# The expert stage worked by whole experts instead of by chunks of 128 rows

## What was changed

A unit of work is now an expert, not a chunk. Its gate (and its up) results for both chunks lie side by side in one PSUM bank, and are signalled once. g1 and u1, whose bias differs between the chunks, stay two operations of 256 columns; u3, th, gu3 and act become one of 512 columns each. Buffers are twice as wide, still two places. Six experts (12 chunks) are woven into the steps, at 32, 34, 36, 38, 40 and 42. The late pieces move with them: o2T and y2 both stand at expert 6 (on TensorE y2 comes after expert 2's down matmuls), xn3 at 8, the router at 9, cwT at 11, bias at 12. The matmuls, their shapes and their number stay.

```diff
@@
-        chunk_at = {**{FFN_FROM + n: n for n in range(NC * AHEAD)}, **{40: 8, 41: 9, 43: 10}}
-        LATE = {11: ("o2T", 1), 12: ("y2", 1), 15: ("xn3", 1), 19: ("router", 1), 23: ("cwT", 1), 25: ("bias", 1)}
+        expert_at = {FFN_FROM + 2 * m: m for m in range(6)}
+        LATE = {6: ("o2T", 1), 8: ("xn3", 1), 9: ("router", 1), 11: ("cwT", 1), 12: ("bias", 1)}
+        LATE_Y2, ROUTER_EXPERT = 6, 9
...
@@ GpSimd
-        def gate_times_up(pool, n):
+        def gate_times_up(pool, m):
-            pool.wait_ge(g1_ready, n + 1)
-            pool.wait_ge(u3_ready, n + 1)
+            pool.wait_ge(g1_ready, NC * (m + 1))
+            pool.wait_ge(u3_ready, m + 1)
...
+            nc.gpsimd.tensor_tensor(gu3[:, m % 2, :], g1[:, m % 2, :], u3[:, m % 2, :], ALU.mult).then_inc(gu3_ready, 1)
@@ ScalarE
-            def expert_half(n):
+            def expert_half(m):
+                at = 4 * (m % NE) + NC
+                act.wait_ge(u_ps, m + 1)
...
+                if m >= 2:
+                    act.wait_ge(u3_ready, m - 1)
+                for c in range(NC):
+                    nc.scalar.activation(u1[:, m % 2, c * S:(c + 1) * S], ps[:, 2 + m % 2, c * S:(c + 1) * S], ACT.Identity,
+                                         bias=bup[:, at + c:at + c + 1]).then_inc(u1_ready, 1)
+                act.wait_ge(g1_ready, NC * (m + 1))
+                if m >= 2:
+                    act.wait_ge(act_ready, m - 1)
+                nc.scalar.activation(th[:, m % 2, :], g1[:, m % 2, :], ACT.Tanh, scale=0.5 * 1.702).then_inc(th_ready, 1)
@@ VectorE
-            def expert_half(n):
+            def expert_half(m):
+                at = c2["gub"][0] + 4 * (m % NE)
+                dve.wait_ge(g_ps, m + 1)
+                for c in range(NC):
+                    nc.vector.tensor_scalar(g1[:, m % 2, c * S:(c + 1) * S], ps[:, m % 2, c * S:(c + 1) * S], w2[:, at + c:at + c + 1], 7.0,
+                                            ALU.add, ALU.min).then_inc(g1_ready, 1)
+                dve.wait_ge(u1_ready, NC * (m + 1))
+
+                nc.vector.tensor_scalar(u3[:, m % 2, :], u1[:, m % 2, :], -6.0, 8.0, ALU.max, ALU.min).then_inc(u3_ready, 1)
+                if m >= 1:
+                    activate(m - 1)
...
+                nc.vector.scalar_tensor_tensor(act_sb[:, m % AHEAD, :, :], th[:, m % 2, :].rearrange("p (c t) -> p c t", c=NC), 1.0,
+                                               gu3[:, m % 2, :].rearrange("p (c t) -> p c t", c=NC), ALU.add, ALU.mult).then_inc(act_ready, 1)
...
+            for m in range(EXPERTS_IN_STEPS, NX):
+                if m in LATE and m != LATE_Y2:
+                    single(*LATE[m])
+                if m == LATE_Y2:
+                    single("y2", 1)
+                expert(m)
+                if m == LATE_Y2:
+                    normalise(2, x2, tiles_of(1), 6)
+                if m == ROUTER_EXPERT:
+                    top_two(1)
@@ TensorE
-            def up(n):
+            def up(m):
...
+                if m >= 2:
+                    pe.wait_ge(g1_ready, NC * (m - 1))
...
+                for c in range(NC):
+                    last = mm(ps[:, m % 2, c * S:(c + 1) * S], gu_sb[:, e, c * P:(c + 1) * P], xnT[:, 2, b * S:(b + 1) * S], start=True, stop=True)
+                last.then_inc(g_ps, 1)
+                if m >= 2:
+                    pe.wait_ge(u1_ready, NC * (m - 1))
+                for c in range(NC):
+                    last = mm(ps[:, 2 + m % 2, c * S:(c + 1) * S], gu_sb[:, e, FI + c * P:FI + (c + 1) * P], xnT[:, 2, b * S:(b + 1) * S],
+                              start=True, stop=True)
+                last.then_inc(u_ps, 1)
...
-            def chunk(n):
+            def expert(m):
+                if m >= AHEAD:
+                    down(m - AHEAD)
+                if m == LATE_Y2:
+                    single("y2", 1)
+                up(m)
```

More of the change, by code:

```diff
@@ L147, in build @@
         spare = big
-        g1, th, u1, u3, gu3 = (spare[:, 2 * S * k:2 * S * (k + 1)].rearrange("p (n t) -> p n t", n=2) for k in range(5))
-        act_sb = spare[:, 10 * S:10 * S + AHEAD * NC * S].rearrange("p (n c t) -> p n c t", n=AHEAD, c=NC)
+        g1, th, u1, u3, gu3 = (spare[:, 2 * NC * S * k:2 * NC * S * (k + 1)].rearrange("p (n t) -> p n t", n=2) for k in range(5))
+        act_sb = spare[:, 10 * NC * S:10 * NC * S + AHEAD * NC * S].rearrange("p (n c t) -> p n c t", n=AHEAD, c=NC)
         qres = spare[:, H1 * T + 2 * H1 * STRIP[1]:H1 * T + 2 * H1 * STRIP[1] + T]
@@ L220, in uses_at @@
             return out + ([BACKGROUND[g]] if g in BACKGROUND else [])
-        chunk_at = {**{FFN_FROM + n: n for n in range(NC * AHEAD)}, **{40: 8, 41: 9, 43: 10}}
-        CHUNKS_IN_STEPS = len(chunk_at)
-        LATE = {11: ("o2T", 1), 12: ("y2", 1), 15: ("xn3", 1), 19: ("router", 1), 23: ("cwT", 1), 25: ("bias", 1)}
-        Y2_CHUNK, ROUTER_CHUNK = (n for n in sorted(LATE) if LATE[n][0] in ("y2", "router"))
+        expert_at = {FFN_FROM + 2 * m: m for m in range(6)}
+        EXPERTS_IN_STEPS = len(expert_at)
+        LATE = {6: ("o2T", 1), 8: ("xn3", 1), 9: ("router", 1), 11: ("cwT", 1), 12: ("bias", 1)}
+        LATE_Y2, ROUTER_EXPERT = 6, 9
         USES = ([("q1", 0), ("o1", 0), ("y1", 0), ("q1", 1), ("o1", 1), ("y1", 1), ("v1", 1), ("xn2", 0), ("q2", 0), ("o1", 2), ("y1", 2)]
-                + [u for g in range(LAST + 1) for u in uses_at(g)] + [LATE[n] for n in sorted(LATE)])
+                + [u for g in range(LAST + 1) for u in uses_at(g)] + [u for m in sorted(LATE) for u in [LATE[m]] + ([("y2", 1)] if m == LATE_Y2 else [])])
         use = {u: k for k, u in enumerate(USES)}
@@ L300, in split_max @@
             nc.gpsimd.tensor_tensor(nmq[:, k, :, :, 2, :], nmr[:, :, :, :], nmq[:, k, :, :, 1, :], ALU.subtract).then_inc(nmq_ready, 1)
-        def gate_times_up(pool, n):
-            pool.wait_ge(g1_ready, n + 1)
-            pool.wait_ge(u3_ready, n + 1)
-            if n >= 2:
-                pool.wait_ge(act_ready, n - 1)
-            nc.gpsimd.tensor_tensor(gu3[:, n % 2, :], g1[:, n % 2, :], u3[:, n % 2, :], ALU.mult).then_inc(gu3_ready, 1)
+        def gate_times_up(pool, m):
+            pool.wait_ge(g1_ready, NC * (m + 1))
+            pool.wait_ge(u3_ready, m + 1)
+            if m >= 2:
+                pool.wait_ge(act_ready, m - 1)
+            nc.gpsimd.tensor_tensor(gu3[:, m % 2, :], g1[:, m % 2, :], u3[:, m % 2, :], ALU.mult).then_inc(gu3_ready, 1)
         @block.gpsimd
@@ L344, in _ @@
                     split_max(pool, UNITS - 1)
-                    for chunk in range(Y2_CHUNK):
-                        gate_times_up(pool, chunk)
+                    for m in range(LATE_Y2):
+                        gate_times_up(pool, m)
                 pool.wait_ge(var_ready, B + 1 + k)
                 nc.gpsimd.tensor_tensor(rstd[:, n, 2 * b:2 * b + 2], veps[:, n, 2 * b:2 * b + 2], mhalf[:, 0:2], ALU.pow).then_inc(rstd_ready, 1)
-            for n in range(Y2_CHUNK, NX * NC):
-                gate_times_up(pool, n)
+            for m in range(LATE_Y2, NX):
+                gate_times_up(pool, m)
         @block.scalar
@@ L458, in max_rows @@
                 nc.scalar.activation(nmp[:, u % 2, :], ps[0:4 * HD2, M7, 0:S], ACT.Copy).then_inc(m7_read, 1)
-            def expert_half(n):
-                bias_u = bup[:, 4 * (n // NC % NE) + NC + n % NC:4 * (n // NC % NE) + NC + n % NC + 1]
-                act.wait_ge(u_ps, n + 1)
-                if n == 0:
+            def expert_half(m):
+                at = 4 * (m % NE) + NC
+                act.wait_ge(u_ps, m + 1)
+                if m == 0:
                     act.wait_ge(bup_ready, 1)
[L465 to L471, removed]
+                if m >= 2:
[7 more added lines that the diff above has]
+                nc.scalar.activation(th[:, m % 2, :], g1[:, m % 2, :], ACT.Tanh, scale=0.5 * 1.702).then_inc(th_ready, 1)
             for g in range(LAST + 1):
@@ L487, in _ @@
                         single(kind, k)
[L488 to L493, removed]
+                if g in expert_at:
+                    expert_half(expert_at[g])
+            for m in range(EXPERTS_IN_STEPS, NX):
+                if m in LATE:
+                    single(*LATE[m])
+                expert_half(m)
         @block.vector
@@ L723, in activate @@
+            def expert(m):
+                expert_half(m)
+                if m >= AHEAD:
+                    combine(m - AHEAD)
+            def activate(m):
+                dve.wait_ge(gu3_ready, m + 1)
+                dve.wait_ge(th_ready, m + 1)
+                if m >= AHEAD:
                     dve.wait_ge(dn_ps, m - AHEAD + 1)
-                nc.vector.scalar_tensor_tensor(act_sb[:, m % AHEAD, c, :], th[:, n % 2, :], 1.0, gu3[:, n % 2, :], ALU.add, ALU.mult).then_inc(act_ready, 1)
+                nc.vector.scalar_tensor_tensor(act_sb[:, m % AHEAD, :, :], th[:, m % 2, :].rearrange("p (c t) -> p c t", c=NC), 1.0,
```

(41 more changed lines are left out.)

## What the kernel has to compute

```python
def _L0_ffn_ref(hidden_states, router_weight, router_bias, gate_up_proj, gate_up_bias, down_proj, down_bias):
    TOP_K = 2; ALPHA = 1.702; LIMIT = 7.0
    flat = hidden_states.reshape(B * S, H)              # 512 x 128
    scores = softmax(flat @ router_weight.T + router_bias)
    topk_w, topk_idx = top_k(scores, TOP_K)
    gu = einsum('th,ehn->ten', flat, gate_up_proj) + gate_up_bias   # I = 256
    gate = minimum(gu[..., :I], LIMIT)
    up = clip(gu[..., I:], -LIMIT, LIMIT)
    act = (up + 1.0) * gate * sigmoid(gate * ALPHA)
    down = einsum('tei,eih->teh', act, down_proj) + down_bias
    gathered = take_along_axis(down, topk_idx[:, :, None], axis=1)
    return (gathered * topk_w[:, :, None]).sum(axis=1)
```

## Where the time went without the edit

| what | before |
|---|---|
| time, median of 3 runs | 176.59 us (174.49 to 178.49) |
| profiled execution, own time | 175.71 us |
| its span in the trace | 173.8 us |
| busy TensorE / VectorE / ScalarE / GpSimd | 138.3 / 130.2 / 91.2 / 49.6 us |
| first gate matmul of the experts | starts at 109.1 us |
| tanh of the second chunk | starts at 114.44 us, ScalarE idle 1.51 us before it, ended by the gate clamp |

### Its profile

One profiled execution on the slowest core, in us unless ns is written; L12 is line 12 of the kernel. 1 busy time (PEld: TensorE's weight loads), 2 busy tenths in 40 slices (PEclk: granted clock), 3 DMA queues, 4 the chain that ended last, 5 costly groups with the idle time before them and its releaser, 6 DMA issues.

```text
span 173.8 us, 3019 instructions
## 1 busy us (share of the span) xinstructions
PE 138.3 (80%) x989; PEld 81.8 (47%) x990; DVE 130.2 (75%) x330; ACT 91.2 (52%) x241; POOL 49.6 (29%) x93
## 2 busy tenths in 40 slices
PE   0178907979479663999999999979999999699973
PEld 0063305864155321233323343545567879479962
DVE  3745985436879788488788788676657999899993
ACT  2011691622870213577687777866955365265530
POOL 8540038001000212021022031332434555164630
PEclk9999975599955855589999999999999999999999
DMA  5998000189850000214000000000000000001001
GB/s 165 341 398 241 0 0 0 17 167 181 157 89 0 0 8 0 38 26 67 5 0 8 6 0 8 6 2 0 4 0 0 0 0 4 0 4 30 0 4 30
DMA packets 7087, 8.71 MB, mean 50 GB/s; under 512 B 664, under 2 KB 4000, under 8 KB 7072
## 3 DMA queue, kind: packets, MB, share of 16 engines
q1 hardware_dynamic: 6784, 7.70, 18.4%
q10 hardware_dynamic: 288, 0.82, 1.3%
HBM read 4.98 MB, written 0.26 MB: 30 GB/s over the span
## 4 chain that ended last, share of the span: by engine, by line
PE 41%; DVE 27%; issue 11%; ACT 9%; POOL 6%; DMA 3%; SPq 0%; DVEq 0%; POOLq 0%; ACTq 0%
PE ps L983 7%; PE ps L971 5%; PE ps L998 4%; PE ps L1017 4%; PE ps L1001 4%; DMA w<-pack 3%; DVE big L724 3%; DVE m L743 3%; ACT pT L443 3%; DVE big L705 3%; DVE xbo L735 3%; PE ps L850 3%; PE ps L859 2%; PE ps L955 2%; DVE xn L522 2%
## 5 line engine op out<-in xcount | busy, mean ns | idle before, releaser
L743 DVE TENSOR_REDUCE m<-ps 128x2 f32<-128x1024 f32 x32 | 38.5, 1219 | 5.9 <-PE ps L955 5.9
L443 ACT ACTIVATE pT<-ps 128x512 f32<-128x512 f32 x64 | 34.7, 598 | 7.2 <-PE ps L971 6.7
L308 POOL TENSOR_TENSOR big<-big 128x256 f32<-128x256 f32 x32 | 25.1, 784 | 31.2 <-DVE big L708 31.2
L998 PE MATMUL ps<-xnT,wexp 128*128 128x256 f32 x64 | 20.2, 397 | 1.7 <-DVE big L705 1.7
L983 PE MATMUL ps<-pT,vaug 128*32 128x256 f32 x256 | 21.2, 403 | 0.0
L467 ACT ACTIVATE big<-ps,bup 128x256 f32<-128x256 f32 x32 | 15.0, 470 | 11.5 <-PE ps L1001 11.2
L971 PE MATMUL ps<-qst,kst 64*128 64x256 bf16 x128 | 18.0, 290 | 1.8 <-ACT pT L443 1.1
L1001 PE MATMUL ps<-xnT,wexp 128*128 128x256 f32 x64 | 19.0, 379 | 0.0
L471 ACT ACTIVATE big<-big 128x256 f32<-128x256 f32 x32 | 13.2, 413 | 10.2 <-DVE big L705 9.7
L1017 PE MATMUL ps<-wexp,big 128*128 128x128 f32 x128 | 17.1, 278 | 1.2 <-DVE xbo L735 1.1
L955 PE MATMUL ps<-kst,qst 64*128 64x512 bf16 x64 | 14.2, 456 | 4.6 <-issue 2.5
(11 more groups left out here) (131 smaller groups left out, 193.0 us busy)
## 6 DMA issues: line engine op xcount, KB each, us to landing
wexp<-gu SPq DMA_DIRECT2D x1, 2048.0 KB, 11.5
kst<-kparts SPq DMA_DIRECT2D x8, 256.0 KB, 5.3
qst<-qparts SPq DMA_DIRECT2D x16, 64.0 KB, 2.4
ctx_sb<-ctxT ACTq DMA_DIRECT2D x1, 512.0 KB, 3.7
w<-pack SPq DMA_DIRECT2D x1, 453.5 KB, 5.8
w<-pack ACTq DMA_DIRECT2D x1, 284.0 KB, 5.1
msk<-maskc SPq DMA_DIRECT2D x1, 280.0 KB, 6.0
xs<-x SPq DMA_DIRECT2D x1, 256.0 KB, 4.4
```

The lines of the kernel that those rows point to most:

```text
L308: nc.gpsimd.tensor_tensor(gu3[:, n % 2, :], g1[:, n % 2, :], u3[:, n % 2, :], ALU.mult).then_inc(gu3_ready, 1)
L443: nc.scalar.activation(pT2[:, g % RING, s::2, :], psb(4 + s).rearrange("p (j q) -> p j q", j=2), ACT.Exp, scale=float(HD2) ** -0.5).then_i ...
L743: nc.vector.tensor_reduce(m2[:, qt, 2 * pair:2 * pair + 2], ps[:, s2_bank(g):s2_bank(g) + 2, :], AX.X, ALU.max).then_inc(m2_ready, 1)
L998: mm(ps[:, n % 2, 0:S], gu_sb[:, e, c * P:(c + 1) * P], xnT[:, 2, b * S:(b + 1) * S], start=True, stop=True).then_inc(g_ps, 1)
```

## A guess before measuring

The prediction took TensorE to bound the experts from 118 to 131 us and VectorE from 137 to 152 us. Its terms, -1.8, +5, -1.2 and +1.5, summed to +3.5 us: 180.0 us, range 174.5 to 185.0.

## On the chip

The edit cost 5.5% of the run time.

| | before | after |
|---|---|---|
| time, median | 176.67 us (4 runs, 174.49 to 178.49) | 185.68 us (4 runs, 184.62 to 186.46) |
| ratio to before | | 1.0549, 95% interval 1.0432 to 1.0666 |
| profiled execution: own time, span | 175.71, 173.8 us | 185.3, 183.5 us |
| busy TensorE / VectorE / ScalarE / GpSimd | 138.3 / 130.2 / 91.2 / 49.6 us | 140.1 / 127.6 / 87.6 / 49.7 us |

Medians are over all runs of a kernel, while the ratios leave out single executions that ran more than 1.5% above the fastest of their kernel.

The account below looks back on a forecast made before the run.

Parts of the forecast that it names:

- The side: The whole kernel: slower than before; chance 0.54 for slower by over 2%, 0.36 within 2%, 0.10 faster by over 2%.
- ScalarE's order holds back the odd step's exponentials: Attention steps with woven experts: exponentials wait for u1 and tanh, idling TensorE about 1.5 us per step pair, +5 us.
- less 1.2 for the top-two work: Attention steps: top-two work falls in a step with no chunk, removing the wait for the second chunk's clamp, -1.2 us.
- The wide operations save 0.3 us an expert in a stretch that VectorE limits: Experts from 137 to 152 us: joined u3 and act save VectorE fixed cost, six experts at 0.3 us, -1.8 us.
- Longer fills at the end and around y2 and xn3: Kernel's end and around y2 and xn3: larger units mean longer fills, +1.5 us.
- The other side, stalls absorbed by the stretch behind them: After the steps: VectorE's shorter list counts and TensorE's earlier stalls are absorbed; kernel then takes about 174 us.

## Afterwards

### Why the prediction was wrong

The prediction was 180.0 us with a range up to 185.0; the kernel took 185.68 us, against 176.67 before. The side was right, the size was not: +3.5 us forecast, +9.0 measured.

**Main cause.** What costs the time is the unit of a whole expert on in-order engines: what is placed together and handed over together, 7.7 us of the 9.7 by which the span grew. The joined operations by themselves don't cost it; with them alone, all work placed as before, the kernel took 177.25 us against 176.25 beside it (ratio 0.997, interval 0.992 to 1.002). The spans, each of one traced execution, go from 173.8 to 183.5 us in three parts:

- The coarse placement, two chunks together in every second step and the late pieces close together: 4.1 us of span (177.9 us with this alone; time 179.93 us, ratio 1.0245). How much of it each of the two makes wasn't separated.
- One signal for both chunks, which share a PSUM bank: 3.6 us (179.9 us of span when each chunk has its bank and signal again; time 181.7 us, ratio 1.0340). ScalarE and VectorE can't start on the first chunk while TensorE works on the second. ScalarE's idle time ahead of u1 rose from 11.5 us before to 27.9 us. Bank, signal and the order of the four pairs of matmuls were changed back together, so the 3.6 us belong to the three of them.
- The joined operations under the coarse placement: 2.0 us net (the difference of 179.9 and 177.9). They lose 2.3 us in the tail, the time from the down matmuls of expert 12 to the end (10.4 against 8.2 us), of which about 1.3 us go with a lower clock in that execution. With one combine moved ahead of the last activation the changed kernel's tail fell from 10.7 to 8.6 us and its time to 183.07 us.

The median times give 3.7, 4.0 and 1.8 us for the same three parts.

The Trainium skill (PSUM — Partial Sum Buffer, PSUM bank collisions raise a hardware error) states that two engines may not be in the same bank and quadrant of partitions at once, even at different bytes. By that rule a consumer can't start on the first chunk while TensorE writes the second into the same bank, so a signal for each chunk asks for a bank for each chunk too. No run here shows a collision.

**Step by step.** The steps are judged by TensorE's marks in one traced execution of each kernel, counted over equal work: the four matmuls of y2 and the router's, 0.9 us together, lie on different sides of the marks in the two kernels.

- *ScalarE's order holds back the odd step's exponentials: +5 us, less 1.2 for the top-two work, so +3.8.* This held in the main. From the first gate matmul to the down matmuls of expert 2 the changed kernel took 29.4 us, before 25.5: +3.9, and +4.4 over equal work. TensorE's idle time in this stage rose from 1.1 to 5.6 us. The chain shows u1, tanh and half an exponential (0.47, 0.52 and 0.50 us) between two key scores. With u1 and tanh put behind the exponentials, waits of about 1.05 us ahead of two of the even steps' key scores fell to 0.17 us and this stage to 27.1 us; new waits of 1.35 and 0.76 us came up, so 2.3 us is what the move gains and not the whole price of the old order. The wait of 1.51 us behind the top-two work is gone (the tanh of the second expert has no idle time before it); what that was worth wasn't isolated.
- *The wide operations save 0.3 us an expert in a stretch that VectorE limits: -1.8 us.* This step failed. The saving was there and the limit was not VectorE's alone. From the down matmuls of expert 2 to those of expert 12, the kernel with the joined operations alone had VectorE busy 1.7 us less than before (27.91 against 29.63 us), yet took 31.1 us against 31.0. In this stretch TensorE was busy 29.2 us before and 29.0 us there, and where no odd piece lies between, both kernels take 2.62 us from one expert's down matmuls to the next. The row on which the step rests has VectorE at 14.11 us of 15, and TensorE at 13.22 beside it. In the changed kernel the same stretch grew to 33.9 us, but only to 32.5 us when each chunk has its bank and signal: from the down matmuls of expert 5 to those of expert 12 VectorE waited 3.1 us for u1, against 1.7 us with a bank and signal for each chunk and 0.5 us before. This cost of the signal outside the attention's steps was not in the sum at all. The Trainium skill (VectorE: DVE Perf Modes, The TRN2 errata — SBUF-src ops pay a fixed extra latency per instruction) states that VectorE's operations on the on-chip memory SBUF pay a fixed cost for each instruction. The trace agrees, with 147 ns saved by joining two activations (832 against 685).
- *Longer fills at the end and around y2 and xn3: +1.5 us.* The mechanism was right and the term too small by more than half: about +1.6 us around the late pieces, part of which is the signal's, and +2.6 us in the tail, 4.2 in all. It was set down as a round figure, without writing out the orders. Around y2 and xn3 TensorE waited 0.61, 0.93 and 0.33 us; in that stage of the kernel before it was idle 0.14 us in all. In the tail a combine whose input was long ready stood behind an activation that waited for a product of 1.59 us.
- *Not foreseen:* TensorE's clock. After these waits the last 16 down matmuls ran at a granted clock of 0.57 and took 3.35 us. The same 16 took 2.02 us at 1.00 in the kernel with the joined operations alone: about 1.3 us of the tail.
- *The other side, stalls absorbed by the stretch behind them:* it did not happen. The +3.9 us up to the down matmuls of expert 2 were never won back. At the down matmuls of expert 12 the changed kernel was 7.1 us behind.

So for everything from the down matmuls of expert 2 on the sum had -0.3 us, and the traces show about +5.

### What to carry to other kernels

Joining operations saved a fixed cost on one engine here, and made the unit that the others wait for twice as long; price both, the second at each place where the chain crosses engines. A saving on an engine counts only down to the next engine's busy time: read the whole row, and not only the fullest column. Keep the join apart from the hand-over: operations can be joined while matmuls, banks, signals and places in the order stay fine. Before putting a round figure on "longer fills", write out each engine's order at the last unit and around each odd piece, and look for ready work that stands behind a wait.

### What the runs showed of the hardware

- The granted clock of TensorE fell in the last microseconds of some kernels only. After 4.42 us with 2.26 us of matmuls, and waits of 1.49 and 0.72 us in them, the changed kernel ran its last 16 matmuls at 0.57. With the combine moved, the last 24 ran after the wait of 1.49 us in one piece and at 1.00. The kernel with a bank and signal for each chunk had waits of 1.35 and 0.72 us and ran at 0.57; the kernel with the joined operations alone had the same two waits, and kept 1.00. So whether a given gap costs the clock isn't told by the gap alone, and why the clock fell stays open. Each of these is one traced execution.
- GpSimd's product has next to no fixed cost to save: 784 ns for 256 columns and 1573 ns for 512. ScalarE's tanh took 413 and 631 ns.
